# Cross-attention and low-rank FFN on eight cores: logits and transposes by pairs of batches in 64-row halves, plain fp32 in place of split products

## What was changed

The inputs come as pairs of batches, 64 rows each, no longer twice and split. A K or Q logit step is now two plain fp32 products of 64 rows, one for each batch of the pair, into two banks. A K or Q transpose step turns both units of a pair in pieces of 64 rows by 128, into two banks that K and Q share; two copies take them out. V's rows are scaled and centred in place, so that the mean of x1 drops out of the last product, and W and the last product are one plain fp32 product per tile. The attention output is turned to positions on partitions by a product with a diagonal of g, scaled there by the norm, added to a turned x, used as the left side of the last product, and turned back for the statistics and the residual. The order lists of the four engines are new, and the warm-up products stand first. Lines left out are marked.

```diff
@@ orders of the instructions of each engine (the old lists, of the same kind, are left out) @@
+    warm_up0 k_logit0 vo_product0 q_logit0 k_turn0 k_logit1 q_shift0 q_shift1 rank_left0 q_logit1 k_logit2 q_shift2
+    q_shift3 k_turn1 q_logit2 q_shift4 q_shift5 k_logit3 q_turn0 q_logit3 w_product0 k_turn2 w_product1 w_product2
+    w_product3 q_turn1 k_logit4 q_logit4 k_turn3 w_product4 w_product5 w_product6 q_turn2 k_logit5 m_product0
+    q_logit5 k_turn4 m_product1 k_logit6 q_turn3 m_product2 m_product3 q_logit6 k_turn5 w_product7 k_logit7
+    g_product0 k_turn6 q_logit7 w_product8 q_turn4 w_product9 w_product10 k_turn7 w_product11 o_product0 m_product4
+    m_product5 q_turn5 square_sum0 m_product6 m_product7 o_turn0 w_product12 g_product1 q_turn6 w_product13
+    w_product14 w_product15 o_product1 q_turn7 rows0 square_sum1 o_product2 o_turn1 ffn_all0 o_product3 square_sum2
+    ffn_all1 o_turn2 square_sum3 rows1 ffn_half0 ffn_half1 o_turn3 rows2 ffn_half2 ffn_half3 ffn_half4 rows3
+    ffn_all2 ffn_all3 ffn_half5 ffn_half6 ffn_half7
...
+    k_exponent0 k_exponent1 v_sum0 v_sum1 k_copy0 k_copy1 q_exponent0 q_exponent1 k_exponent2 k_exponent3 rb_copy0
+    v_sum2 v_sum3 q_exponent2 q_exponent3 vr_sum0 k_copy2 k_copy3 k_exponent4 k_exponent5 vr_centre0 q_exponent4
+    q_exponent5 v_centre0 q_copy0 q_copy1 v_centre1 v_centre2 v_centre3 k_copy4 k_copy5 k_exponent6 k_exponent7
+    w_copy0 q_copy2 q_copy3 q_exponent6 q_exponent7 k_exponent8 k_copy6 k_exponent9 k_copy7 q_exponent8 q_copy4
+    q_exponent9 q_copy5 k_exponent10 k_exponent11 k_copy8 k_copy9 q_exponent10 q_copy6 q_copy7 k_exponent12
+    k_exponent13 m_copy0 k_copy10 k_copy11 q_exponent11 q_exponent12 q_exponent13 w_copy1 k_copy12 k_copy13
+    k_exponent14 k_exponent15 q_copy8 q_copy9 q_exponent14 q_exponent15 k_copy14 k_copy15 o_square0 o_bias0 q_copy10
+    q_copy11 w_copy2 m_copy1 q_copy12 q_copy13 w_copy3 o_square1 o_bias1 q_copy14 q_copy15 rows_copy0 o_bias2
+    o_square2 o_bias3 o_square3 rows_copy1 rows_copy2 rows_copy3
...
+    x_rstd0 q_norm0 q_norm1 q_norm2 q_norm3 x_rstd1 q_norm4 q_norm5 q_norm6 q_norm7 q_norm8 q_norm9 q_norm10
+    q_norm11 q_norm12 q_norm13 norm_pow0 q_norm14 q_norm15 x1_add0 norm_pow1 norm_pow2 norm_pow3 x1_bias0 x1_bias1
+    x1_rstd0 x1_bias2 x1_bias3 x1_rstd1
...
-    if v < 2 * CHUNKS:
-        return v // CHUNKS, v % CHUNKS
-    return 2 + v % 2, (v - 2 * CHUNKS) // 2
+    return v // HALF, v % HALF // 2, v % 2
...
-        ps_kt = bank("ps_kt")
         ps_q = [bank("ps_q0"), bank("ps_q1")]
-        ps_qt = bank("ps_qt")
+        ps_t = es.enter_context(nc.psum_tensor("ps_t", [P, 2, BANK], F32))
         ps_m = bank("ps_m")
-        ps_o = bank("ps_o")
+        ps_w = bank("ps_w")
...
+            sp.dma_start(c_sb[:, 0, :], c_pair[0]).then_inc(c_in[0], 16)
+            sp.dma_start(wk_sb[:, 0:P], wk[:, 0:P]).then_inc(wk_in[0], 16)
+            sp.dma_start(x_sb[:, 0, :], x_pair[0]).then_inc(x_in[0], 16)
+            sp.dma_start(wk_sb[:, P:HID], wk[:, P:HID]).then_inc(wk_in[1], 16)
+            sp.dma_start(wq_sb[:], wq).then_inc(wq_in, 16)
             sp.dma_start(vo_sb[:], vo_w).then_inc(vo_in, 16)
-            sp.dma_start(c_in[:, 0, :], ctx_dup[0]).then_inc(c_landed[1], 16)
-            sp.dma_start(x_in[:, 0, :], x_dup[0]).then_inc(x_landed[1], 16)
-            sp.dma_start(ctxT[:], ctx_t).then_inc(ctxT_in, 16)
-            sp.dma_start(c_in[:, 1, :], ctx_dup[1]).then_inc(c_landed[2], 16)
-            sp.dma_start(vu_sb[:], v_t).then_inc(v_in, 16)
-            sp.dma_start(x_in[:, 1, :], x_dup[1]).then_inc(x_landed[2], 16)
             sp.dma_start(cols_sb[:], cols).then_inc(cols_in, 16)
-            sp.wait_ge(c_hi_ok[1], 1)
-            sp.wait_ge(c_ok, 1)
-            sp.dma_start(c_in[:, 0, :], ctx_dup[2]).then_inc(c_landed[3], 16)
-            sp.dma_start(r4_sb[:], r4).then_inc(r4_in, 16)
+            sp.dma_start(rs_sb[:], r_small).then_inc(rs_in, 16)
+            sp.dma_start(v_sb[:, 0:2, :], v_t[:, 0:2, :]).then_inc(v_in[0], 16)
+            sp.dma_start(v_sb[:, 2:4, :], v_t[:, 2:4, :]).then_inc(v_in[1], 16)
+            sp.dma_start(ctxT[:, 0:2, :, :], ctx_t[:, 0:2, :, :]).then_inc(ctxT_in[0], 16)
+            sp.dma_start(u_sb[:, 0:2, :], u_t[:, 0:2, :]).then_inc(u_in[0], 16)
+            sp.dma_start(c_sb[:, 1, :], c_pair[1]).then_inc(c_in[1], 16)
+            sp.dma_start(u_sb[:, 2:4, :], u_t[:, 2:4, :]).then_inc(u_in[1], 16)
+            sp.dma_start(vr_sb[:], vr).then_inc(vr_in, 16)
+            sp.dma_start(x_sb[:, 1, :], x_pair[1]).then_inc(x_in[1], 16)
+            sp.dma_start(ctxT[:, 2:4, :, :], ctx_t[:, 2:4, :, :]).then_inc(ctxT_in[1], 16)
+            sp.dma_start(xT[:, 0, :, :], x_t[:, 0, :, :]).then_inc(xT_in[0], 16)
             sp.dma_start(bias_bc[:], bias.to_broadcast([P, N])).then_inc(bc_in, 16)
-            sp.dma_start(x_pair[:], x_nat).then_inc(x_pair_in, 16)
-            sp.wait_ge(x_ok, 2)
-            sp.wait_ge(x_hi_ok, 2)
-            sp.dma_start(x_in[:, 0, :], x_dup[2]).then_inc(x_landed[3], 16)
-            sp.wait_ge(v_hi_ok, R_TILES)
-            for r in range(R_TILES):
-                sp.wait_ge(v_lo_ok[r], 1)
-            sp.dma_start(vu_sb[:], u_t).then_inc(u_in, 16)
+            sp.dma_start(xT[:, 1, :, :], x_t[:, 1, :, :]).then_inc(xT_in[1], 16)
...
-            def k_logit(k):
-                b, t = key_unit(k)
-                if k == 0:
-                    pe.wait_ge(c_first_ok, 2)
-                elif t == 0:
-                    pe.wait_ge(c_ok, b)
-                wait(pe, k_exp, k - 1)
-                for w in (WkT_hi, WkT_lo):
-                    if k < 2:
-                        pe.wait_ge(wk_hi_ok if w is WkT_hi else wk_lo_ok, k + 1)
-                    last = pe.matmul(ps_kl[k % 2][:], w[:, t * P:(t + 1) * P], c_stack[:, b, :], start=(w is WkT_hi),
-                                     stop=(w is WkT_lo))
+            def k_logit(u):
+                p, t = u // TILES, u % TILES
+                if t == 0:
+                    pe.wait_ge(c_in[p], 16)
+                if u < 2:
+                    pe.wait_ge(wk_in[u], 16)
+                wait(pe, k_exp, 2 * u)
+                for h in range(2):
+                    r = rows_of(h)
+                    last = pe.matmul(ps_kl[h][:], wk_sb[r, t * P:(t + 1) * P], c_sb[r, p, :], start=True, stop=True)
                 last.then_inc(k_logits, 1)
-            def k_turn(k):
-                if k == 0:
+            def k_turn(u):
+                if u == 0:
                     pe.wait_ge(ident_ok, 1)
-                pe.wait_ge(k_exp, k + 1)
-                copied(pe, k_sb, K_COPY_VECTOR, k)
-                for j in range(CHUNKS):
-                    last = pe.transpose(ps_kt[:, j * P:(j + 1) * P], ek[k % 4][:, j * P:(j + 1) * P], ident[:])
+                pe.wait_ge(k_exp, 2 * u + 2)
+                turns_copied(pe, turns_until("k_turn", u) - 1)
+                for h in range(2):
+                    for j in range(CHUNKS):
+                        at = (h * CHUNKS + j) * P // 2
+                        for g in range(2):
+                            last = pe.transpose(ps_t[:, g, at:at + P // 2], ek[(2 * u + h) % EK_BUFS][halves(g), j * P:(j + 1) * P],
+                                                ident[halves(g), halves(g)])
                 last.then_inc(k_tr, 1)
...
+            def q_logit(w):
+                p, j = w // CHUNKS, w % CHUNKS
+                if w == 0:
+                    pe.wait_ge(wq_in, 16)
+                if j == 0:
+                    pe.wait_ge(x_hat, p + 1)
+                released(pe, 2 * w)
+                for h in range(2):
+                    r = rows_of(h)
+                    last = pe.matmul(ps_q[h][:], xh[r, p, j * P:(j + 1) * P], wq_sb[r, :], start=True, stop=True)
+                last.then_inc(q_logits, 1)
...
+            def q_turn(w):
+                pe.wait_ge(q_norm, 2 * w + 2)
+                turns_copied(pe, turns_until("q_turn", w) - 1)
+                for h in range(2):
+                    for t in range(TILES):
+                        at = (h * TILES + t) * P // 2
+                        for g in range(2):
+                            last = pe.transpose(ps_t[:, g, at:at + P // 2], qn[(2 * w + h) % QN_BUFS][halves(g), 2 * t:2 * t + 2, :],
+                                                ident[halves(g), halves(g)])
+                last.then_inc(q_tr, 1)
...
-                for a, b in ((V_hi, U_hi), (V_lo, U_hi), (V_hi, U_lo)):
-                    pe.matmul(ps[:], a[:, r, i * P:(i + 1) * P], b[:, r, :], start=(r == 0 and a is V_hi and b is U_hi),
-                              stop=False)
+                pe.matmul(ps_w[:], v_sb[:, r, i * P:(i + 1) * P], u_sb[:, r, :], start=(r == 0), stop=False)
...
-            def ffn_product(p, i, cols, bank_at):
-                at = slice(i * P, (i + 1) * P)
-                for a, b in ((x1T_hi, W_hi), (x1T_lo, W_hi), (x1T_hi, W_lo)):
```

(141 more changed lines are left out.)

762 lines of the change are left out of this document (250 added, 512 removed).

## The program it belongs to

```python
def xattn(q, k, v, Wq, Wk, Wv, Wo, bo, g):       # q = layernorm(x), k = v = ctx: 32 x 64 x 512
    qh = einsum('bcn,oc->bon', q, Wq)  -> b, 8 heads, 64, 512   # kh, vh alike
    qh = softmax(qh, axis=-2) * 64 ** -0.5       # over the 64 rows of a head
    kh = softmax(kh, axis=-1)                    # over the 512 positions
    context = einsum('bhdn,bhen->bhde', kh, vh)
    out = einsum('bhde,bhdn->bhen', context, qh) -> b, 512, 512
    out = einsum('bcn,oc->bon', out, Wo) + bo
    norm = maximum(sqrt(sum(out * out, axis=1)), 1e-12)   # by position
    return out / norm * g * 8

def ffn(x, ...):
    W_eff = U_top * relu(S_top * alpha + beta) @ Vh_top + U_tail * S_tail @ Vh_tail \
            + U_tail_r * S_tail_r * relu(D) @ R @ Vh_tail_r     # 512 x 512, inner 64 + 448 + 4
    return einsum('bsi,oi->bso', x, W_eff) + bias

x = x + xattn(layernorm(x), ctx, ctx, ...)
x = x + ffn(layernorm(x), ...)
```

## Where the time went without the edit

| | before |
|---|---|
| time, median of 3 runs | 99.74 us (99.34 to 100.69) |
| span of the profiled execution, slowest core | 92.4 us (cores 91.1 to 92.4) |
| granted TensorE clock, mean of a core | 1.000 (one core 0.981) |
| TensorE busy | 80.0 us, 87% |
| VectorE busy | 77.3 us, 84% |
| ScalarE busy | 54.2 us, 59% |
| GpSimd busy | 49.8 us, 54% |
| read from and written to device memory by the core | 6.59 and 0.52 MB |

### Its profile

The page is one execution under the profiler, slowest core; times in us unless marked ns, Lnnn a source line. Parts: engine busy times, 40 slices in busy tenths (PEclk is TensorE's granted clock), DMA queues, the critical chain, the costliest instruction groups (busy, mean ns, idle before and its releaser), DMA issues.

```text
span 92.4 us, 2072 instructions; the slowest of 8 cores (91.1 to 92.4 us)
## 1 busy us (share of the span) xinstructions
PE 80.0 (87%) x513; PEld 56.3 (61%) x513; DVE 77.3 (84%) x171; ACT 54.2 (59%) x115; POOL 49.8 (54%) x57
## 2 busy tenths in 40 slices
PE   0017895969999999999589999999999999999993
PEld 0013583547767385588243274898768888967991
DVE  3057799999989999989999999999898923989790
ACT  0082658599999999999836086774454036501400
POOL 4400074826572689779991235049669940466700
DMA  0797999993400000000000830000000000000023
GB/s 0 218 180 234 339 296 314 316 226 125 156 11 0 0 4 0 0 0 7 0 0 4 287 167 0 4 7 0 0 0 0 0 7 0 0 4 0 0 97 137
DMA packets 3107, 7.25 MB, mean 78 GB/s; under 512 B 468, under 2 KB 980, under 8 KB 2840
## 3 DMA queue, kind: packets, MB, share of 16 engines
q1 hardware_dynamic: 3096, 7.12, 25.3%
HBM read 6.59 MB, written 0.52 MB: 77 GB/s over the span
## 4 chain that ended last, share of the span: by engine, by line
PE 74%; DVE 10%; issue 7%; DMA 4%; ACT 2%; SPq 0%; DVEq 0%; ACTq 0%
PE ps_kl L643 12%; PE ps_kl L501 9%; PE ps_m L525 8%; PE ps_qt L566 7%; PE ps_q L550 6%; PE ps_kt L511 6%; PE ps_o L572 5%; DMA k_first_sb<-k_first 4%; PE ps_kl L660 3%; PE ps_q L660 3%; DVE neg_max_k L866 3%; PE ps_kt L708 2%; PE ps_m L572 2%; PE ps_q L559 2%; PE ps_kt L614 2%
## 5 line engine op out<-in xcount | busy, mean ns | idle before, releaser
L407 POOL TENSOR_TENSOR qn<-eq,rec_q 128x512 f32<-128x512 f32 x16 | 16.6, 1048 | 11.2 <-DVE rec_q L904 10.7
L501 PE MATMUL ps_kl<-c_stack,WkT_hi 128*128 128x512 f32 x16 | 7.9, 494 | 8.6 <-ACT WkT_hi L723 6.7
L741 ACT ACTIVATE ek<-ps_kl,neg_max_k 128x512 f32<-128x512 f32 x16 | 11.1, 699 | 2.9 <-DVE neg_max_k L866 2.9
L768 ACT ACTIVATE qT<-ps_qt 128x512 f32<-128x512 f32 x15 | 9.0, 601 | 5.9 <-PE ps_qt L566 5.9
L866 DVE TENSOR_REDUCE neg_max_k<-ps_kl 128x1 f32<-128x512 f32 x16 | 10.6, 676 | 1.7 <-PE ps_kl L501 1.4
L900 DVE TENSOR_REDUCE sum_q<-eq 128x8 f32<-128x512 f32 x16 | 10.6, 670 | 0.1
L749 ACT ACTIVATE ekT<-ps_kt 128x512 f32<-128x512 f32 x15 | 9.1, 607 | 2.6 <-PE ps_kt L511 2.5
L511 PE MATMUL ps_kt<-ident,ek 128*128 128x128 f32 x64 | 10.2, 284 | 0.0
L501 PEld LDWEIGHTS ps_kl<-c_stack,WkT_hi 128*128 128x128 f32 x16 | 3.4, 215 | 11.0 <-issue 10.8
L566 PEld LDWEIGHTS ps_qt<-ident,qn 128*128 128x128 f32 x64 | 7.5, 141 | 4.2 <-issue 3.0
L566 PE MATMUL ps_qt<-ident,qn 128*128 128x128 f32 x64 | 9.9, 277 | 0.1
(11 more groups left out here) (169 smaller groups left out, 198.1 us busy)
## 6 DMA issues: line engine op xcount, KB each, us to landing
vu_sb<-v_t SPq DMA_DIRECT2D x1, 1024.0 KB, 11.9
vu_sb<-u_t SPq DMA_DIRECT2D x1, 1024.0 KB, 6.0
c_in<-ctx_dup SPq DMA_DIRECT2D x3, 256.0 KB, 7.6
x_in<-x_dup SPq DMA_DIRECT2D x3, 256.0 KB, 7.9
q_first_sb<-q_first SPq DMA_DIRECT2D x2, 256.0 KB, 5.5
ctxT<-ctx_t SPq DMA_DIRECT2D x1, 512.0 KB, 8.6
x_pair<-x_nat SPq DMA_DIRECT2D x1, 512.0 KB, 10.7
r_sb<-r SPq DMA_DIRECT2D x1, 290.6 KB
```

The lines of the kernel that those rows point to most:

```text
L407: pool.tensor_tensor(qn[v % 2][:], eq[v % 3][:], rec_q[:, v, :].unsqueeze(2).to_broadcast([P, HEADS, DH]), ALU.mult).then_inc(q_norm, 1)
L501: last = pe.matmul(ps_kl[k % 2][:], w[:, t * P:(t + 1) * P], c_stack[:, b, :], start=(w is WkT_hi), stop=(w is WkT_lo))
L741: act.activation(ek[k % 4][:], ps_kl[k % 2][:], ACT.Exp, bias=neg_max_k[:, k:k + 1], accum_out=sum_k[:, b // 2, t, b % 2:b % 2 + 1]).then_ ...
L768: act.activation(qT[b][:, :, j * P:(j + 1) * P], ps_qt[:].rearrange("p (t n) -> p t n", t=TILES), ACT.Copy).then_inc(q_sb[0], 1)
```

## A guess before measuring

ScalarE was taken as the new limit at about 60 us, ending the last transposes near 66 us; a tail of about 12 us made a 78 us span, plus 7.3 us about 85. Predicted 85.3 us, range 80.5 to 91.5.

## Measured

Change in run time: -3.3%.

The kernel after takes 96.41 us (median of 4, 95.98 to 97.08), the kernel before 99.76 us in the same comparison: a ratio of 0.967, with a 95% interval of 0.957 to 0.977. That is 3.3 us less, where 14.4 were forecast, and above the forecast range of 80.5 to 91.5 us.

A forecast was written before the change was run, and what follows sets the result against it.

The forecast's parts named there:

- the first step: On TensorE, the price of a plain full product of 512 columns, taken as 0.44 to 0.47 us.
- I take a plain full product of 512 columns as 0.44 to 0.47 us: On TensorE, a plain fp32 product would take 0.44 to 0.47 us where three split ones took 0.70.
- the 7.4 us forecast: K and Q logits on TensorE: from 64 x 0.23 to 32 x 0.234, 7.4 us less.
- TensorE falls to about 58 us: TensorE's busy time, 80.0 us before, would fall to about 58 us through logits, W, last product, transposes and norm rows.
- the broadcast norm rows: A term on TensorE: broadcast norm rows would cost about 2 us less.
- 64-row logits run side by side: Two 64-row logits on TensorE would overlap as 64-wide products do, a pair costing 0.47 us in place of 0.93.
- Transposes as halves up to 7 less: Transposes on TensorE, done as halves, would save up to 7 us.
- VectorE has about 57 left: VectorE would lose about 20 us (low parts of U, W, x1, W sum, y rest) and keep about 57.
- ScalarE is the new limit at 60 us: ScalarE would bound the kernel: evacuations, exponents, V's sums and centring and W copies, about 60 us in fixed order.
- It waits some 2 us for V: At the start, ScalarE would begin near 5.5 us and wait some 2 us for V.
- The 7.3 us between span and median time: Added to the forecast span of 78 us to give a time of about 85 us.
- The strongest way to the other side: Plain full-width products take twice as long or 64-row halves do not overlap; with pairs waiting on one transpose bank, 102 us.

## Review

### Why the prediction was wrong

The direction was right and the size was not: 85.3 us was forecast, 96.41 measured, from 99.76. The main cause of the measured gain is not less work. In most of its executions the kernel before runs at a granted TensorE clock of 0.81 from 52 us to the end (a median core takes 97.75 us, at full clock 92.35), and the kernel after showed no such stretch: its median core takes 93.7 us, 1.4 us more than the kernel before at full clock. A clock worth 5.4 us was won, and a part of it was spent on more work and a new wait. The prediction had no word on the clock. Against the kernel before at full clock, from which it reckoned, the kernel after gains nothing or next to nothing: its median core is slower, and the four of its 32 core executions at 0.98 or more took 91.65 us in the median against 92.35. So the direction came right by luck.

What decides on that clock was found on the kernel before. With the low parts of U and V no longer made, 58 of 64 core executions of the two kernels without them had a mean clock of 0.98 or more, whether W was plain or fp32r, and the one with the split kernel's number of fp32r products took 96.25 us, before beside it 99.59; with them made and W plain, 26 of 40 were near 0.91 and the time was 104.43 us. The change leaves those steps out.

The group of the kernel before on which the first step turns, from its page:

```profile
L525 PE MATMUL ps_m<-ekT,ctxT 128*64 128x512 f32 x32 | 7.5, 598 | 0.0
```

Step by step:

- **"I take a plain full product of 512 columns as 0.44 to 0.47 us" failed, and carries most of the miss.** The row behind it, eight instructions in 1.87 us, was read as eight products. The program has 16 such products for the 32 instructions of the group above, so the eight were four products, at 0.47 each and 64 columns wide; the four transposes of 0.44 us are one instruction each and no measure for a product. After, a full plain product takes 0.86 to 0.92 us at full clock, and W put plain in the kernel before took 0.86 against 0.70 split. An fp32r product takes 0.23. The Trainium skill, in "FP8 and Floating Point Precision", section TensorE Precision Notes, states that true fp32 takes four passes through the array; the traces agree. The logits lost the 7.4 us forecast (0.91 to 1.06 us for a pair, before 0.93). W, forecast at 3.8 us less, became 16 x 0.22 = 3.5 us more, and cost 2.6 to 2.8 us of span in the kernel before. The last product, forecast at 1.9 less, takes 7.3 us in the chain after and 5.9 before. Together that is about 7.4 + 7.3 + 3.3 = 18 us of TensorE.
- **"TensorE falls to about 58 us" failed: it is busy 84.2.** Besides these 18 us, an estimate from the pieces of the two chains gives 1 to 3 us for transposes that saved less than the 7 forecast, about 3 us for work done at a clock of 0.50, and about 2 us for a term left at nothing: the broadcast norm rows (2.2 us in the chain before) were counted as saved, but the products with the diagonal of g that turn the attention output, 2.2 us in the chain after, were not counted.
- **"64-row logits run side by side" held.** Two plain products of 64 rows take the 0.91 us of one full one. Overlap was never the doubtful term.
- **"Transposes as halves up to 7 less" was right in kind.** Steps fell from 0.88 to 0.49 to 0.64 us; with whole transposes put back alone the kernel lost 2.3 us by the ratios and 4.3 by the medians.
- **"VectorE has about 57 left" held (54.7), "ScalarE is the new limit at 60 us" failed.** The terms listed for ScalarE add up to 51.8 us and not to 60, and it is busy 53.1. It waits for TensorE 6.3 us at the Q copies alone, and behind 25.3 us the chain does not touch it. The last transposes end at 80.5 us, not near 66, and behind them come 15.0 us, not 12. ScalarE comes to limit when TensorE's work is thinned: with half of W's products left out, 7.4 us of work, the time fell by 4.4 us, and the chain ran over ScalarE up to 37.5 us.
- **"It waits some 2 us for V" missed the wait that counted.** A 136 KB transfer, the fifteenth of twenty in its queue, landed at 23.4 us on the slowest core, ScalarE stood on it, and TensorE's wait of 2.4 us was followed by 6 us at a granted clock of 0.50, where a pair of logits took 2.08 us. With that transfer issued ahead of V the ratio to the kernel before went from 0.967 to 0.940.
- **"The 7.3 us between span and median time" was no constant.** Time and slowest span differ by 1.5 to 1.9 us in the executions of before and by 1.5 to 1.6 in those of after. The other 5.7 us were the clock, which one trace at 1.00 could not show.
- The strongest way to the other side, that plain products take twice as long, was named and given 102 us. It came true in its condition, and the price was wrong. It was reckoned from a time that held the low clock: less 5.7 us it would have been 96.3. That is said afterwards and was not tested.

What stays open: which part of making the low parts brings the clock down. The fall comes 3 to 4 us after GpSimd's four steps on V (5.6 us of work, 43 to 49 us) and ahead of VectorE's on U (from 57 us), so V's are the nearer suspect and U's cannot start it. Leaving them out also moves the 1 MB transfer of U. Held back by 1.5 us it changed nothing; its full place of before was not tried, and GpSimd's steps were not taken out alone. That the same steps explain the clock of the kernel after is inferred: they are gone there and so is the 0.81, but they were not put back into it. Nor are they the only cause of a low clock: 6 of the 64 core executions without them were near 0.91, and of the kernel after with half of W left out, and with the transfer moved, one execution in four each had four cores at a mean of 0.79 to 0.93.

### What to carry to other kernels

Count an operation's instructions in the trace against the program before pricing one: in this trace a plain fp32 product is two instructions and costs four fp32r ones (0.92 against 0.23 us), so one plain product in place of three split ones costs TensorE time (16 x 0.22 us) and is bought for the elementwise steps that fall away. Look at time less span of several executions before using one trace as the kernel's time: 7.3 us here in place of 1.5 was a sign that the trace was not of the usual execution. Then compare two kernels core by core at the same granted clock before calling a gain less work. And order the loads by the first wait of an engine with a fixed list, small ones first: 136 KB landing late cost 1.6 to 2.7 us.

### What the runs showed of the hardware that was not expected

- A third granted clock of 0.81, between the levels of 1.2 and 2.4 GHz, came in on all eight cores at 51.5 to 52.5 us of a usual execution of the kernel before, with TensorE fully busy before and after, and stayed to the end; an fp32r product of 512 columns went from 0.23 to 0.26 us. The Trainium skill tells of such a state, 13/16 from a limit on peak current, in "TensorE: Matmul & The Clock Gate", section Seeing it yourself. The 0.81 agrees.
- The same place says that the whole die goes to that clock. Here neighbouring cores (0 and 1, 2 and 3, and so on) did so in pairs: in an execution of the kernel with the three fp32r products and no low parts cores 0 and 1 were at 0.912 and cores 2 and 3 at 1.00, and the other way round in another. In 34 executions of the kernel before the two cores of a pair were always both low or both full, and in 20 of them the pairs of one die differed. The measurement decides.
- The same sequence of TensorE instructions kept 0.98 or more in 28 of 32 core executions with eight elementwise steps on GpSimd and VectorE taken out, and in 22 of 56 with them left in, on one chip; the fall at 52 us comes before any product that reads what they make (the first is at 60 us).
- The stretch at 0.50 in the start of the kernel after lay at different places on the cores of one execution, near 10 to 17 us, 24 to 31 us or in part at both, and the cores with the late one alone took 95.5 us where those with the early one alone took 91.9 to 92.3.
